# Graph layer with nearest neighbours: product blocks beside the scores in single matmuls, spread over the score halves

## The diff under test

Scores are now issued by half and products by unit, a unit being one of a block's four matmuls. The same 576 units are dealt out over the 432 halves from tile 10 on, so each half is followed by one or two. The waits of a block lie before its first unit, its semaphore increment behind its last one. The quarter at which the neighbour table's product (`x_w2`) comes is chosen from the units instead of the blocks.

```diff
--- before.py
+++ after.py
@@ -99,20 +99,20 @@
     STEPS = NG * GT
     HEAD = HEAD_STEPS * STEP_BLOCKS
     BLOCKS = STEPS * STEP_BLOCKS
-    FIRST_U = FIRST_TILE * NQ
+    FIRST_HALF = FIRST_TILE * NH
     SLOTS_HEAD, SLOTS_TAIL = 3, 4
 
-    def blocks_by(u):
-        return max(0, (u + 1 - FIRST_U) * HEAD // (NT * NQ - FIRST_U))
+    def units_by(v):
+        return max(0, (v + 1 - FIRST_HALF) * HEAD * TPB // (NT * NH - FIRST_HALF))
 
     def chains_by(u):
-        return blocks_by(u) // BPG
+        return units_by(2 * u + 1) // (TPB * BPG)
 
     table_at = {}
     for g in range(1, NG):
         for u in range((g * GT + 4) * NQ, (g * GT + 7) * NQ):
-            s, b = divmod(blocks_by(u), STEP_BLOCKS)
-            if s % 2 == 0 and b == 2 and g - 1 not in table_at.values():
+            odd_steps, into = divmod(units_by(2 * u - 1), 2 * STEP_BLOCKS * TPB)
+            if 5 <= into <= 8 and g - 1 not in table_at.values():
                 table_at[u] = g - 1
     assert len(table_at) == NG - 1
 
@@ -742,40 +742,45 @@
                 mm = pe.matmul(gb[:, k, :], zTh[:, 0:P], zTh[:, 0:BLK], start=True, stop=True)
             mm.then_inc(bits_set, 1)
 
-            def score_quarter(t, par, q):
-
-                for h in range(2 * q, 2 * q + 2):
-                    pe.wait_ge(seeded, t * NH + h + 1)
-                    for c in range(2):
-                        bank = gb[:, 2 * (h % 2) + c, :]
-                        cols = slice((2 * h + c) * BLK, (2 * h + c + 1) * BLK)
-                        pe.matmul(bank, stat_h[:, par, :], zTh[:, cols], start=False, stop=False, skip_group_check=True)
-                        pe.matmul(bank, stat_h[:, par, :], zTl[:, cols], start=False, stop=False, skip_group_check=True)
-                        mm = pe.matmul(bank, stat_l[:, par, :], zTh[:, cols], start=False, stop=True, skip_group_check=True)
-                    mm.then_inc(gram_ready, 1)
-
-            def a_block(n):
+            def score_half(t, par, h):
+
+                pe.wait_ge(seeded, t * NH + h + 1)
+                for c in range(2):
+                    bank = gb[:, 2 * (h % 2) + c, :]
+                    cols = slice((2 * h + c) * BLK, (2 * h + c + 1) * BLK)
+                    pe.matmul(bank, stat_h[:, par, :], zTh[:, cols], start=False, stop=False, skip_group_check=True)
+                    pe.matmul(bank, stat_h[:, par, :], zTl[:, cols], start=False, stop=False, skip_group_check=True)
+                    mm = pe.matmul(bank, stat_l[:, par, :], zTh[:, cols], start=False, stop=True, skip_group_check=True)
+                mm.then_inc(gram_ready, 1)
+
+            def a_unit(n, jt):
 
                 s, i = divmod(n, STEP_BLOCKS)
                 par, (c, b) = s % 2, divmod(i, BPG)
                 g = s // GT
-                if b == 0:
+                if b == 0 and jt == 0:
                     if s >= (NG - 1) * GT + 2:
                         pe.wait_ge(ofin_ready, (s - (NG - 1) * GT - 2) * IBS + c + 1)
                     else:
                         pe.wait_ge(prod_free, s * IBS + c + 1)
-                if n % (GT * STEP_BLOCKS) == 0:
+                if n % (GT * STEP_BLOCKS) == 0 and jt == 0:
                     if g < NG - 2:
                         pe.wait_ge(ycur_ready, g + 1)
                     else:
                         pe.wait_ge(ycur_tail, g - (NG - 2) + 1)
                 a, landed, count = a_slot(n)
-                pe.wait_ge(landed, count)
+                if jt == 0:
+                    pe.wait_ge(landed, count)
+                k = b * TPB + jt
+                mm = pe.matmul(pp[:, par, c, :], ycur[:, g % 2, k, :], a[:, jt * BLK:(jt + 1) * BLK],
+                               start=(k == 0), stop=(k == GT - 1))
+                if jt == TPB - 1:
+                    mm.then_inc(prod_ready if b == BPG - 1 else block_used, 1)
+
+            def a_block(n):
+
                 for jt in range(TPB):
-                    k = b * TPB + jt
-                    mm = pe.matmul(pp[:, par, c, :], ycur[:, g % 2, k, :], a[:, jt * BLK:(jt + 1) * BLK],
-                                   start=(k == 0), stop=(k == GT - 1))
-                mm.then_inc(prod_ready if b == BPG - 1 else block_used, 1)
+                    a_unit(n, jt)
 
             def x_w2(g, banks, xt=xw_g):
                 pe.wait_ge(xtg_loaded, 16 * (g + 1))
@@ -787,19 +792,20 @@
             in_table = None
             for t in range(NT):
                 pe.wait_ge(stat_ready, t + 1)
-                for q in range(NQ):
-                    u = t * NQ + q
-                    if u in table_at:
+                for h in range(NH):
+                    u, v = t * NQ + h // 2, t * NH + h
+                    if h % 2 == 0 and u in table_at:
                         in_table = table_at[u]
-                        odd_steps = blocks_by(u) // STEP_BLOCKS // 2
+                        odd_steps = units_by(v - 1) // (2 * STEP_BLOCKS * TPB)
                         pe.wait_ge(prod_free, 2 * IBS * (odd_steps + 1))
                         x_w2(in_table, px)
-                    score_quarter(t, t % 2, q)
-                    for n in range(blocks_by(u - 1), blocks_by(u)):
+                    score_half(t, t % 2, h)
+                    for unit in range(units_by(v - 1), units_by(v)):
+                        n, jt = divmod(unit, TPB)
                         if in_table is not None and n // STEP_BLOCKS % 2:
                             pe.wait_ge(yw_done, in_table + 2)
                             in_table = None
-                        a_block(n)
+                        a_unit(n, jt)
             assert in_table is None
```

## What the kernel has to compute

```python
def _lap_mul(A, x):
    d = 1.0 / jnp.sqrt(jnp.sum(A, axis=-1))
    return d[:, None] * (A @ (d[:, None] * x))
z = _lap_mul(A, x) @ W1 + b1
z = jax.nn.leaky_relu(z, negative_slope=0.1)
sq = jnp.sum(z * z, axis=-1)
d2 = sq[:, None] + sq[None, :] - 2.0 * (z @ z.T)
d2 = jnp.maximum(d2, 0.0)
S = jnp.sqrt(d2 + 1e-10)
S = jnp.exp(-S / (2.0 * sigma))
order = jnp.argsort(-S, axis=-1)
ranks = jnp.argsort(order, axis=-1)
S = jnp.where(ranks < k, S, 0.0)       # only the four nearest rows keep a weight
A2 = S + A
out = _lap_mul(A2, x) @ W2 + b2
...
x = _layernorm(x + out, axis=-1)
```

## Baseline

| | us |
|---|---|
| time, median of 3 | 3015.95 (3014.74 to 3016.57) |
| the profiled execution's own time | 3016.01 |
| its span in the profile | 3013.9 |
| busy: TensorE matmuls / weight loads | 2662.7 (88%) / 1429.8 (47%) |
| busy: VectorE / ScalarE / GpSimd | 2104.7 (70%) / 1149.4 (38%) / 339.7 (11%) |

### Its profile

One profiled execution on the slowest core, in us unless ns is written; L12 is line 12 of the kernel. 1 busy time (PEld: TensorE's weight loads), 2 busy tenths in 40 slices (PEclk: granted clock), 3 DMA queues, 4 the chain that ended last, 5 costly groups with the idle time before them and its releaser, 6 DMA issues.

```text
span 3013.9 us, 22472 instructions
## 1 busy us (share of the span) xinstructions
PE 2662.7 (88%) x7780; PEld 1429.8 (47%) x7780; DVE 2104.7 (70%) x2312; ACT 1149.4 (38%) x1387; POOL 339.7 (11%) x348
## 2 busy tenths in 40 slices
PE   0477899999999997779999999999999999999996
PEld 0133344444444444445555555555555555444443
DVE  5888876755421127999888888888888888332366
ACT  0000000000010007887777777777677776100000
POOL 0000000000000000000000000000000000477760
PEclk9688999999999999999999999999999999999998
DMA  9999988767467761003333333333333333899995
GB/s 373 388 394 406 378 334 333 322 272 300 181 225 283 287 237 56 1 29 125 133 126 126 133 133 126 139 119 133 126 132 133 125 137 121 300 362 361 366 353 181
DMA packets 123164, 662.31 MB, mean 220 GB/s; under 512 B 14256, under 2 KB 39344, under 8 KB 47536
## 3 DMA queue, kind: packets, MB, share of 16 engines
q1 hardware_dynamic: 95776, 627.28, 54.6%
q0 software_dynamic: 9344, 20.99, 2.1%
q10 hardware_dynamic: 17936, 12.65, 1.4%
HBM read 652.48 MB, written 8.39 MB: 219 GB/s over the span
## 4 chain that ended last, share of the span: by engine, by line
PE 52%; issue 29%; ACT 12%; DVE 5%; POOL 1%; DMA 1%; POOLq 0%; DVEq 0%; ACTq 0%
PE pp L776 26%; PE pp L709 9%; ACT y L562 6%; ACT gb L553 6%; PE gb L752 5%; PE gb L754 4%; PE gb L753 4%; DVE cand L974 2%; DVE cand_at L979 2%; POOL rows L496 1%; PE pp L698 1%; PE gb L681 1%; PE pp L669 0%; PE pp L783 0%; DMA a_tail<-adjb 0%
## 5 line engine op out<-in xcount | busy, mean ns | idle before, releaser
L974 DVE MAX8 cand<-y 128x8 f32<-128x2048 f32 x256 | 585.1, 2286 | 132.8 <-ACT y L562 132.6
L562 ACT ACTIVATE y<-gb 128x1024 f32<-128x1024 f32 x512 | 519.4, 1014 | 334.2 <-PE gb L754 322.9
L752 PE MATMUL gb<-zTh,stat_h 128*128 128x512 f32 x1024 | 481.9, 471 | 139.8 <-ACT gb L553 139.8
L979 DVE FIND_INDEX8 cand_at<-cand,y 128x8 uint32<-128x2048 f32 x256 | 584.9, 2285 | 0.3 <-issue 0.3
L845 DVE TENSOR_TENSOR acc<-acc,ring 128x2048 f32<-128x2048 f32 x202 | 463.1, 2292 | 152.5 <-DMA ring<-adjb 150.6
L553 ACT ACTIVATE gb<-sqb 128x1024 f32<-128x1024 f32 x512 | 526.4, 1028 | 16.8 <-PE gb L742 0.6
L776 PE MATMUL pp<-a_ring,ycur 128*128 128x512 f32 x1152 | 517.7, 592 | 0.0
L754 PE MATMUL gb<-zTh,stat_l 128*128 128x512 f32 x1024 | 405.0, 395 | 0.0
L753 PE MATMUL gb<-zTl,stat_h 128*128 128x512 f32 x1024 | 404.2, 395 | 0.0
L776 PE MATMUL pp<-a_tail,ycur 128*128 128x512 f32 x896 | 388.3, 595 | 1.4 <-DMA a_tail<-adjb 1.4
L669 PE MATMUL pp<-ring,y 128*128 128x512 f32 x720 | 332.5, 618 | 41.4 <-ACT d_all L516 22.5
(11 more groups left out here) (105 smaller groups left out, 1068.0 us busy)
## 6 DMA issues: line engine op xcount, KB each, us to landing
ring<-adjb SPq DMA_DIRECT2D x308, 1024.0 KB, 9.6
a_ring<-adjb SPq DMA_DIRECT2D x144, 1024.0 KB, 4.8
a_tail<-adjb SPq DMA_DIRECT2D x112, 1024.0 KB, 6.9
aggT<-adjb SPq DMA_DIRECT2D x26, 1024.0 KB, 12.3
ycur<-x SPq DMA_DIRECT2D x8, 512.0 KB, 6.1
yw_table<-xw_g POOLq DMA_DIRECT2D x8, 512.0 KB, 4.1
rows<-yw_table,nb_all POOLq DMA_INDIRECT x256
xb<-x ACTq DMA_DIRECT2D x8, 512.0 KB, 12.8
```

Source lines behind the costliest of these rows:

```text
L562: act.activation(keys[:, q, (h % 2) * HW:(h % 2 + 1) * HW], gb[:, 2 * (h % 2):2 * (h % 2) + 2, :].rearrange("p a b -> p (a b)"), ACT.Copy) ...
L752: pe.matmul(bank, stat_h[:, par, :], zTh[:, cols], start=False, stop=False, skip_group_check=True)
L974: dve.max(cand[:, k % 2, q * TOP:(q + 1) * TOP], keys[:, q, :]).then_inc(knn_step, 1)
L979: dve.max_index(cand_at[:, k, q * TOP:(q + 1) * TOP], cand[:, k % 2, q * TOP:(q + 1) * TOP], keys[:, q, :]).then_inc(quarter_free, 1)
```

## Measured

The kernel now needs 3.7% less time.

The kernel with the change takes 2902.93 us (2901.47 to 2906.16), the kernel before in the same comparison 3016.26 us: 113.3 us less, ratio 0.9626 (95% interval 0.9609 to 0.9642). The profiled execution has a span of 2902.2 us, against 3013.9 us.

A forecast was written before the change was run, and what follows sets the result against it. The prediction took VectorE and TensorE as about equal bounds after the change, at 5.25 us a quarter: 0.46 us less in each of 216 quarters, about 98 us saved, giving 2918 us, range 2893 to 2960.

The forecast's parts named there:

- Nobody is full: Where score quarters and product blocks share TensorE, VectorE, ScalarE and TensorE each wait: 64.9, 155.8 and 44.6 us in 600 us.
- both waits should nearly vanish: With one or two product matmuls behind each half, VectorE's 64.9 us and TensorE's 44.6 us of waits in 600 us nearly go.
- Behind a block ScalarE starves, then TensorE waits while ScalarE catches up: Behind a product block two halves come back to back; ScalarE's waits were 155.8 us, TensorE's 44.6 us in 600 us.
- Its test: An eviction and a seed, 2.04 us, fit under TensorE's 0.86 + 1.38 + 0.86 us until it wants the same banks again.
- The switch between score and product matmuls costs nothing: On TensorE, eight product passes of 0.43 us and one score matmul fill 3.66 us, so switching costs nothing visible either way.
- the small chance given to 3056 us: Slower case, chance 0.03: nearly 580 additional switches each expose 0.24 us, 138 us more against 98 saved.
- 5.25 us a quarter: Forecast pace of score quarters from tile 10 on, a little over the greater of TensorE's and VectorE's needs, down from 5.71.
- two floors: Time needed per score quarter: TensorE alone 5.05 us from its matmuls, VectorE 5.09 us, its 5.71 less 0.62 us of waits.
- 0.46 was forecast: Saving in us for each of the 216 quarters from tile 10 on, about 98 us in all; ceiling 134 us.

## Afterwards

### Why the prediction was right, and where it was off

The prediction was 2918 us with a range of 2893 to 2960; the measured time is 2902.93 us.

*The main cause.* A score quarter runs as two halves on TensorE. A half can start only when ScalarE has evicted the half before last from the same PSUM banks and has written the next seed, the value that the scores are added to, into them. Before, two of three quarters were followed by a whole block of four product matmuls (2.78 + 3.43 = 6.2 us on TensorE) and the third by nothing. In the third, TensorE had 2.78 us of work while ScalarE needed two evictions and two seeds of 1.01 to 1.03 us each, so TensorE stood in front of each of the next two halves: the starts of its matmuls show 1.68 us lost in every three quarters, 16.88 us in place of 15.2 us. The change deals the same products out evenly, so that every quarter gives TensorE at least what ScalarE needs, and three quarters then take 15.21 us. With 72 such patterns this makes 72 x 1.67 = 120 us by estimate; 113.3 us were measured. The runs show that the evenness is the cause. With two or three product matmuls behind each quarter, none between its halves, the kernel took 2910.3 us. With whole blocks dealt out by half, every second one between two halves, it took 3033.1 us. With one, three and four in turn, as many pieces as with two or three but one quarter short of work again, it took 2957.4 us. And with the kernel before left as it was but its seeds cut to half (which leaves half of the seed out of the scores), it took 2958.6 us: ScalarE's time behind the lean quarter was what TensorE waited for.

The Trainium skill, in "Perfetto Trace Analysis", section "Optimization Strategy", says that where the most contended engine changes over time, interleaving the regimes may help, and advises to look for the gaps on that engine and the semaphore behind each. The trace agrees: the lean and the full quarter were two regimes in a pattern of three quarters, and the gaps of 0.95 and 0.51 us lay before two score matmuls that ScalarE's seeds released.

*"Nobody is full" and "both waits should nearly vanish"*, that is TensorE's wait for seeds and VectorE's for evictions, were right. From 1700 to 2300 us TensorE's wait for seeds fell from 44.6 to 3.0 us, VectorE's for evictions from 64.9 to 10.4 us.

*"Behind a block ScalarE starves, then TensorE waits while ScalarE catches up"* was right about the exchange, but it did not say which quarter loses the time, and so it put too much on the place of the products behind each half. Its test, that an eviction and a seed (2.04 us) must fit under what TensorE has to do until it wants the same banks again, is borne out: behind the lean quarter before this was one half, 1.38 us, and TensorE waited. But products between the halves are not needed to pass it. Two or three of them behind each quarter, with nothing between its halves, give 106 us of the 113 us as well, so the place itself is worth some 7 us at most; the evenness, which the prediction did not name, carries the rest.

*"The switch between score and product matmuls costs nothing"*, and with it the small chance given to 3056 us (0.24 us for each additional switch), was right: with some 580 additional switches the pattern of three quarters lasts 15.21 us, which is the sum of its matmuls at the old spacing (36 x 0.23 + 16 x 0.43 = 15.2 us). The weight loads, 0.19 us for each matmul, stay hidden under the matmul in front.

*The term that was mis-sized* is the pace after the change. The prediction took 5.25 us a quarter, a margin of 0.16 us over the greater of two floors (TensorE 5.05, VectorE 5.09), for which it gave no row. In the middle of the stretch, from 1700 to 2300 us, a quarter takes 5.16 us: 5.07 us of the pattern, 4 x 1.78 / 116 = 0.06 us for the neighbour table's product, which the floor of 5.05 us left out, and 3.0 / 116 = 0.03 us of waits for seeds. VectorE, with 5.09 us of work a quarter, slows TensorE hardly at all; one wait of 5.65 us for it, early in the stretch, is the exception. Over the whole stretch, from the first score matmul of tile 10 (1335.37 us before, 1336.38 us after) to the last matmul of the same kind (2571.22 and 2457.94 us), 1235.85 us became 1121.56 us, thus 5.72 and 5.19 us a quarter: 0.53 us for each of 216 quarters where 0.46 was forecast, 114 in place of 98 us. (0.46 x 216 is 99 us; the prediction's sum is 1 us off there.)

*What bounds the stretch now.* TensorE, by the chain of waits: from 1700 to 2300 us over 96% of it are TensorE's matmuls. VectorE is close (574.41 of 600 us busy). So another gain in the products' order would have little left to take here: TensorE's listed waits from 1700 to 2300 us add up to 3 us.

### What to carry to other kernels

When side work on one engine is dealt out in lumps, look at the leanest turn and not at the average: every turn in which that engine has less work than its partner needs left a wait here that the full turns did not give back. Two pairs of banks lay between the two engines; no run shows what more of them would do. Cutting the lumps until the leanest turn reaches the partner's time was enough: the leanest turn took 2.78 + 1.68 = 4.46 us for lack of work, a deal with at least 2.78 + 1.72 = 4.5 us kept 106 of the 113 us, and one with 2.78 + 0.86 = 3.64 us lost 47 us of them again. Read such waits from the starts of the instructions: the list of waits had 44.6 us in 600 us before, the starts 1.68 us in each 16.88 us, by estimate some 60 us. And test with an uneven deal in as many pieces.

### What was not expected of the hardware

*Busy share hid the loss.* From 1700 to 2300 us TensorE was busy for 555.45 us before and for 596.96 us after, 7% more, while the number of quarters grew by 11% (419 to 465 matmuls of one kind). Ends of matmuls are modelled, and a matmul behind a product or a wait is drawn longer (588 ns on average for the first kind of score matmul after, 475 ns before) although the starts stand 0.23 us apart as ever. The Trainium skill, "Perfetto Trace Analysis", section "Identifying the Most-Contended Engine", warns that the matmul busy share is no good measure of how near TensorE is to its peak; this trace agrees, with 93% busy before and 11% still to be had.

*One wait cost twice.* In front of its first product for the neighbour table the changed kernel's TensorE waits 5.65 us for one of VectorE's additions, and its clock falls.

```profile
1412.98 3.78 PE L788 MATMUL pp<-w,xw_g 128*128 128x128 f32 x16 [5.65 <-DVE aggT L962]
```

The windows view of the changed kernel (columns: length; busy PE, PEld, DVE, ACT, POOL; granted clock; DMA share; GB/s), and the chain with the table's product then and at a later table:

```profile
1408.00:1410.00 2.00, 0.00 (x0) 0.00 (x0) 1.85 (x4) 0.59 (x1) 0.00 (x0) 1.00 0.62 258
1410.00:1412.00 2.00, 0.00 (x0) 0.00 (x0) 2.00 (x1) 0.00 (x0) 0.00 (x0) 0.50 0.00 0
1412.00:1414.00 2.00, 1.02 (x5) 1.02 (x5) 2.00 (x5) 0.00 (x0) 0.00 (x0) 0.50 0.00 0
1414.00:1416.00 2.00, 2.00 (x11) 2.00 (x11) 1.85 (x3) 0.00 (x0) 0.00 (x0) 0.50 0.00 0
1416.00:1418.00 2.00, 2.00 (x10) 1.78 (x10) 2.00 (x2) 0.00 (x0) 0.00 (x0) 0.79 0.00 0
```

```profile
1412.98 3.78 PE pp L788 x16
...
1725.62 1.78 PE pp L788 x16
```

From 1410 us, while TensorE still stands idle, the granted clock is 0.50, the lower of its two levels (1.2 GHz), and the same 16 instructions take 3.78 us where they take 1.78 us at full clock: 2 us on top of the wait.

*Weight loads of the full array hide under matmuls of the full array.* Score matmuls start 0.23 us apart, each with a weight load of 0.19 us of its own, which starts together with the matmul in front. In the kernel before:

```profile
1899.85 0.39 PE L752 MATMUL gb<-zTh,stat_h 128*128 128x512 f32 x1
1899.85 0.19 PEld L753 LDWEIGHTS gb<-zTl,stat_h 128*128 128x128 f32 x1
1900.08 0.39 PE L753 MATMUL gb<-zTl,stat_h 128*128 128x512 f32 x1
```

The Trainium skill, "TensorE: Matmul & The Clock Gate", section "The mechanism", lists that weight loads overlap matmuls in flight only where their row groups differ, and says above that list that a load into the background weight buffer is pulled ahead too. The trace contradicts the "only" of the list, and the measurement decides; which buffer a load went to, no row shows.
